# Third duo's self-attention scores moved behind the second's, into two other banks; the next tokens normalised ahead of the last two groups

**Profile.** One profiled execution on the slowest core, in us unless ns is written; L12 is line 12 of the kernel. 1 busy time (PEld: TensorE's weight loads), 2 busy tenths in 40 slices (PEclk: granted clock), 3 DMA queues, 4 the chain that ended last, 5 costly groups with the idle time before them and its releaser, 6 DMA issues.

```text
span 2717.2 us, 64345 instructions
## 1 busy us (share of the span) xinstructions
PE 2661.8 (98%) x24290; PEld 2294.3 (84%) x24290; DVE 1697.6 (62%) x6361; ACT 1270.3 (47%) x4171; POOL 1172.8 (43%) x1452
## 2 busy tenths in 40 slices
PE   8889999999999999999999999999999999999988
PEld 7768888888888888888888888888888888888876
DVE  3547666666566576576566665665765766666654
ACT  3335545444454454455454444544544544544442
POOL 2434544445445345445345454443454443444432
PEclk9899999999999999999999999999999999999999
DMA  6353533344433425435336344336344344233320
GB/s 207 124 173 117 167 98 136 111 139 157 156 93 141 142 87 195 126 114 164 95 112 188 96 157 151 93 113 210 97 145 133 103 133 141 94 99 97 117 69 5
DMA packets 178841, 346.00 MB, mean 127 GB/s; under 512 B 18333, under 2 KB 142822, under 8 KB 169446
## 3 DMA queue, kind: packets, MB, share of 16 engines
q1 hardware_dynamic: 168454, 195.08, 24.9%
q0 software_dynamic: 10080, 146.81, 14.9%
HBM read 303.18 MB, written 38.67 MB: 126 GB/s over the span
## 4 chain that ended last, share of the span: by engine, by line
PE 89%; DVE 6%; issue 2%; POOL 2%; ACT 0%; DMA 0%; DVEq 0%; SPq 0%; POOLq 0%; ACTq 0%
PE proj L732 20%; PE sum L1102 16%; PE score L732 12%; PE proj L752 9%; PE sum L752 7%; PE sum L732 6%; PE score L945 3%; PE proj L1123 3%; PE sum L969 3%; PE tr L956 2%; POOL rstd L629 1%; PE tr L1102 1%; DVE prob L1770 1%; DVE pT L1788 1%; PE score L1060 1%
## 5 line engine op out<-in xcount | busy, mean ns | idle before, releaser
L682 POOL TENSOR_TENSOR prob<-prob,rtotal 128x375 f32<-128x375 f32 x672 | 545.6, 812 | 544.2 <-DVE rtotal L1779 543.1
L1188 ACT ACTIVATE prob<-prob,negmax 128x375 f32<-128x375 f32 (+1 forms) x686 | 418.1, 609 | 344.7 <-DVE negmax L1770 318.0
L1102 PE MATMUL sum<-pT,ctx 32*128 32x224 f32 (+1 forms) x4608 | 474.8, 354 | 0.9 <-DVE qcT L1760 0.9
L1102 PE MATMUL tr<-pT,ctx 32*128 32x224 f32 (+1 forms) x4608 | 474.8, 354 | 0.0
L1102 PEld LDWEIGHTS sum<-pT,ctx 32*128 32x128 f32 (+1 forms) x4608 | 424.7, 185 | 32.9 <-issue 18.6
L1102 PEld LDWEIGHTS tr<-pT,ctx 32*128 32x128 f32 (+1 forms) x4608 | 424.6, 185 | 0.0
L1770 DVE CUSTOM_DVE_ANT_0 prob<-score,cbias 128x375 f32<-128x375 f32 x672 | 353.1, 525 | 100.3 <-PE score L732 100.1
L732 PE MATMUL score<-ctx_parts,qc_high 128*128 128x376 f32 x1344 | 368.1, 355 | 11.8 <-DVE negmax L1770 9.7
L1788 DVE STREAM_TRANSPOSE pT<-prob 128x384 f32<-128x384 f32 x672 | 374.1, 560 | 0.3 <-issue 0.3
L636 POOL TENSOR_TENSOR prob<-prob,rtotal 112x448 f32<-112x448 f32 x192 | 178.4, 930 | 411.5 <-DVE rtotal L1628 408.2
L1285 ACT ACTIVATE prob<-prob,negmax 112x112 f32<-112x112 f32 x768 | 287.2, 376 | 102.8 <-DVE negmax L1646 100.0
(11 more groups left out here) (318 smaller groups left out, 5306.8 us busy)
## 6 DMA issues: line engine op xcount, KB each, us to landing
w_vq_parts<-sa_v_parts POOLq DMA_DIRECT2D x24, 2048.0 KB, 8.9
w_kf<-ff_w SPq DMA_DIRECT2D x48, 1024.0 KB, 6.6
w_kf_parts<-sa_k_parts POOLq DMA_DIRECT2D x23, 2048.0 KB, 9.1
w_vq_parts<-sa_q_parts POOLq DMA_DIRECT2D x23, 2048.0 KB, 8.7
ctx<-ctx SPq DMA_DIRECT2D x192, 176.0 KB
stage<-sa_kv SPq DMA_DIRECT2D x24, 512.0 KB, 3.9
sa_v_parts<-stage_parts SPq DMA_DIRECT2D x12, 1024.0 KB, 5.1
sa_q_parts<-stage_parts SPq DMA_DIRECT2D x12, 1024.0 KB, 4.9
```

The lines of the kernel that those rows point to most:

```text
L682: pool.tensor_tensor(row, row, rtotal[:, G * SG + i:G * SG + i + 1].broadcast_to([P, S2]), ALU.mult).then_inc(prob_ready, 1)
L1102: ins = pe.matmul(bank[:, 0:HT * R], ctx4[keys_of, m // (HALVES // NB), j, :], pT[keys_of, m % 2, :, j * R:(j + 1) * R], start=j == 0, sto ...
L1188: act.activation(o, i, ACT.Exp, bias=negmax[0:rows, col:col + 1], scale=scale, accum_out=total[0:rows, col:col + 1]).then_inc(exp_ready, 1)
```

**Starting point.**

| | before |
|---|---|
| median of three runs (lowest to highest) | 2717.49 us (2716.77 to 2717.88) |
| the profiled execution: its own time, its span | 2719.05 us, 2717.2 us |
| TensorE matmul busy | 2661.8 us, 98% of the span |
| TensorE weight load busy | 2294.3 us, 84% |
| VectorE busy | 1697.6 us, 62% |
| ScalarE busy | 1270.3 us, 47% |
| GpSimd busy | 1172.8 us, 43% |
| mean granted clock of TensorE | 0.994 of full speed |

**Reference program.**

```python
def step(t, p):                       # six layers, t is 8 x 112 x 256
    tn = _ln(t, norm_g, norm_b)
    t = _mha(tn, tn, skv, sq, sow, sob, tgt_mask) + t      # self-attention, 16 heads of 64
    tn = _ln(t, norm_g, norm_b)
    t = _mha(src, tn, ckv, cq, cow, cob, src_mask) + t     # cross-attention over 375 context rows
    tn = _ln(t, pg, pb)
    t = t + (jax.nn.relu(tn @ w1 + b1) @ w2 + b2)          # feed-forward, 256 -> 1024 -> 256
    return (t, None)
```

**Patch.** TensorE computes the third duo's scores (`self_scores(at, 2)`) directly behind the second's, ahead of the cross-attention's `out_rows`, into the banks proj0 and sum0. The fourth duo's scores take the place that the third's had, and the place in the feed-forward where the fourth's stood is left empty. VectorE and ScalarE take the third duo's maxima and exponentials behind the second's; one pair of increments after the maxima of groups 4 and 5 hands proj0 and sum0 back. In the feed-forward VectorE takes the averages of the next tokens behind the first hidden chunk and normalises them ahead of the last; GpSimd computes their deviations ahead of groups 6 and 7. The counters are moved to match.

```diff
+    THIRD_FILLS = {"proj0": V2 + QC_FILLS + HC + CV_FILLS, "sum0": SUM_Q + HALF + QC_FILLS + HALVES}
+    SCORE_BANKS = ("score0", "score1")
+    THIRD_BANKS = ("proj0", "sum0")
...
@@ GpSimd
-                    for g in range(4, 7):
+                    for g in range(4, 6):
                         normalise_group(at, g)
                     for i in range(NB):
                         inverse_deviation(at)
-                    normalise_group(at, 7)
+                    for g in range(6, SG):
+                        normalise_group(at, g)
@@ TensorE
-            def self_scores(at, duo):
+            def self_scores(at, duo, names=SCORE_BANKS):
 
                 b, c = heads_of(duo)
-                pe.wait_ge(negmax_ready, at.at("negmax", at.self_0 + 2 * duo))
+                if names == SCORE_BANKS:
+                    pe.wait_ge(negmax_ready, at.at("negmax", at.self_0 + 2 * duo))
+                else:
+                    for name in names:
+                        fill(at, name)
...
                     if not final:
                         self_scores(at, 1)
+                        self_scores(at, 2, THIRD_BANKS)
                     weights("c_o")
                     out_rows(at, [oT[:, c, :] for c in range(HC)], [c_o[:, c, :] for c in range(HC)], written=2,
                              slots=OUT_SLOTS)
...
                         if b == 1 and not final:
-                            self_scores(at, 2)
+                            self_scores(at, 3)
                             self_transposes(at, 2)
                             self_transposes(at, 3)
...
-                    chunked(at, f_1, tnT, range(FC // 2))
-                    if not final:
-                        self_scores(at, 3)
-                    chunked(at, f_1, tnT, range(FC // 2, FC))
+                    chunked(at, f_1, tnT, range(FC))
@@ ScalarE
                     if not final:
+                        for name in THIRD_BANKS:
+                            at.next(name)
                         self_exponentials(at, 2)
                         self_exponentials(at, 3)
+                        self_exponentials(at, 4)
+                        self_exponentials(at, 5)
                         self_probabilities(at, 0)
                         self_probabilities(at, 2)
...
                     for c in range(0, FC, 2):
                         if c < FC // 2 and not final:
-                            self_exponentials(at, 4, range(c, c + 2))
+                            self_exponentials(at, 6, range(c, c + 2))
                         chunk(at, hT[:, c, :], T2, ACT.Relu, bias=f_b1[:, c:c + 1])
-                        if final:
-                            continue
-                        if c < FC // 2:
-                            self_exponentials(at, 5, range(c, c + 2))
-                        else:
-                            self_exponentials(at, 6, range(c - FC // 2, c - FC // 2 + 2))
+                        if c < FC // 2 and not final:
+                            self_exponentials(at, 7, range(c, c + 2))
                     if final:
                         break
-                    self_exponentials(at, 7)
@@ VectorE
                     if not final:
                         self_maxima(at, 2)
                         self_maxima(at, 3)
+                        self_maxima(at, 4)
+                        self_maxima(at, 5)
                         self_reciprocals(at, 2)
+                        dve.wait_ge(negmax_ready, at.at("negmax", at.self_0 + 6))
+                        for name in THIRD_BANKS:
+                            dve.sem_inc(taken[name], 1)
...
                     if not final:
-                        self_maxima(at, 4)
+                        self_maxima(at, 6)
                         attended(at, 1)
-                        self_maxima(at, 5)
+                        self_maxima(at, 7)
...
+                    self_reciprocals(at, 4)
+                    self_reciprocals(at, 5)
                     hidden(1)
-                    self_reciprocals(at, 4)
+                    both_averages(at, next_tokens)
                     hidden(3)
-                    self_reciprocals(at, 5)
-                    self_maxima(at, 6)
+                    self_reciprocals(at, 6)
+                    self_reciprocals(at, 7)
                     hidden(5)
-                    self_maxima(at, 7)
+                    normed(at, next_tokens, tn_next)
                     hidden(7)
-                    self_reciprocals(at, 6)
-                    both_averages(at, next_tokens)
-                    self_reciprocals(at, 7)
-                    normed(at, next_tokens, tn_next)
```

More of the change, by code:

```diff
@@ L125, in attention_layers @@
     BEFORE_SUMS = {"sum0": SUM_Q + HALF + QC_FILLS, "sum1": SUM_Q + HALF + QC_FILLS, "tr0": QC_FILLS, "tr1": QC_FILLS}
-    MAIN = {"proj0": V2 + QC_FILLS + HC + CV_FILLS + 1 + FC // 2 + 1, "proj1": FF_OUT + 1, "score0": QC_FILLS + (SG + NT) // 2,
-            "score1": QC_FILLS + (SG + NT) // 2, "tr0": QC_FILLS + HALVES + SG // 2, "tr1": QC_FILLS + HALVES + SG // 2,
-            "sum0": SUM_Q + HALF + QC_FILLS + HALVES + DUOS // 2, "sum1": SUM_Q + HALF + QC_FILLS + HALVES + 1 + DUOS // 2 + 1,
+    THIRD_FILLS = {"proj0": V2 + QC_FILLS + HC + CV_FILLS, "sum0": SUM_Q + HALF + QC_FILLS + HALVES}
+    SCORE_BANKS = ("score0", "score1")
+    THIRD_BANKS = ("proj0", "sum0")
+    MAIN = {"proj0": V2 + QC_FILLS + HC + CV_FILLS + 1 + 1 + FC // 2 + 1, "proj1": FF_OUT + 1, "score0": QC_FILLS + (SG + NT) // 2 - 1,
+            "score1": QC_FILLS + (SG + NT) // 2 - 1, "tr0": QC_FILLS + HALVES + SG // 2, "tr1": QC_FILLS + HALVES + SG // 2,
+            "sum0": SUM_Q + HALF + QC_FILLS + HALVES + 1 + DUOS // 2, "sum1": SUM_Q + HALF + QC_FILLS + HALVES + 1 + DUOS // 2 + 1,
             "stats": 3, "tn": 3 * NB, "resid": 3, "negmax": SG + NT, "exp": SG + NT,
@@ L944, in self_scores @@
                         rows = slice(h * D, (h + 1) * D)
-                        ins = pe.matmul(banks[f"score{h}"][0:S, n * S:(n + 1) * S], qT[rows, c + n, b * S:(b + 1) * S],
+                        ins = pe.matmul(banks[names[h]][0:S, n * S:(n + 1) * S], qT[rows, c + n, b * S:(b + 1) * S],
                                         kT[rows, c + n, b * S:(b + 1) * S], start=True, stop=True)
                         if n == G - 1:
-                            done(ins, f"score{h}")
+                            done(ins, names[h])
             def self_transposes(at, g):
@@ L1639, in self_maxima @@
                 name = f"score{k % 2}"
+                filled = at.score_0 + k // 2 + 1
+                if at.part == MAIN_LOOP and g // 2 == 2:
+                    name = THIRD_BANKS[g % 2]
+                    filled = THIRD_FILLS[name] + 1
+                elif at.part == MAIN_LOOP and g // 2 == 3:
+                    filled -= 1
                 if g >= PROBS:
                     gate(ready[f"tr{g % 2}"], at.at(f"tr{g % 2}", at.tr_0 + (g - PROBS) // 2 + 1))
-                gate(ready[name], at.at(name, at.score_0 + k // 2 + 1))
+                gate(ready[name], at.at(name, filled))
                 for h in range(G):
```

**Forecast.** The prediction took TensorE, busy for 98% of the span, to bound the kernel, so only its idle stretches count, 23 times each. Its terms: 2717.5 - 12 + 23 + 5 = 2733.5, about 2734 us, range 2722 to 2746 us.

**Outcome.** The edit cost 0.64% of the run time.

| | before | after |
|---|---|---|
| median (lowest to highest), 4 runs each | 2717.68 us (2716.77 to 2718.51) | 2735.09 us (2733.58 to 2735.99) |
| ratio to before, 95% interval | | 1.0064 (1.0046 to 1.0081) |
| span of the profiled execution | 2717.2 us | 2733.4 us |

What follows compares the result with a forecast made beforehand.

Steps and rivals of the forecast that it cites:

- The size of the stop: Cross-attention's out_rows: terms 4 and 5 wait for VectorE's release of proj0, TensorE stands about 1.0 us, +23 us.
- The gain from the next tokens: Between the halves of the feed-forward's output: tokens normalised earlier bring back 0.5 of 0.72 us idle, -12 us.
- The missed term: Hidden chunks: without the fourth duo's scores, loads wait for ScalarE to empty proj0, 0.2 us more, +5 us.
- the premise that moving work costs nothing: Whole kernel: TensorE's work is neither added nor removed, so only its idle stretches count, 23 times each.
- The strongest way to the other side: At out_rows: proj0 released before term 4 is due, or stop absorbed; about 2701 us; faster by over 0.2%: chance 0.08.

**Why the prediction was right in its time, and which term missed.**

**The main cause.** The changed kernel is slower because `out_rows`, the cross-attention's output product, waits for an eviction it does not need. It takes the number of proj0's fills from the running count and reckons back two. The third duo's scores now put one more fill of proj0 in front of it, so its fifth and sixth terms wait until VectorE hands back the scores of that duo. With that one count corrected, and nothing else changed, the kernel fell from 2735.09 to 2707.66 us, and the stretch from the first batch's loads to the second's from 4.42 to 3.33 us.

**The size of the stop** was forecast at 1.0 us in each of 23 iterations, +23 us. It is 1.09 us, +24.9 us. The forecast was built from what was on the page before: a burst of scores of about 1 us, four groups of maxima at 0.78 us from a known start, eight terms of known length. Two small errors nearly cancelled: from the start of the second duo's scores the output begins after 1.76 us against 2.0 reckoned, since the third duo's scores cost 0.79 us only, and the release comes after 4.54 us against 4.7. The forecast's own two times, a release at 1216.3 and a term due at 1215.4, are 0.9 us apart, which is 21 us; it was rounded up to 1.0. The Trainium skill's page "TensorE: Matmul & The Clock Gate", section "Step-by-step: what each phase is for", says that "The MATMULs themselves stay in program order"; the trace agrees, as no later product filled the 1.21 us for which the loads stood.

**The gain from the next tokens** was forecast at 0.5 of the 0.72 us for which loads stood idle between the halves of the feed-forward's output, -12 us. It is 0.49 us, -11.4 us. The tokens' move alone, on the kernel before, gave all of it: 2704.89 us. In the changed kernel 0.34 us of it hangs on that move (with the tokens' work put back last it took 2743.06 us), and 0.15 us comes with the duos' move already, which takes one reciprocal out of VectorE's way to the tokens.

**The missed term** is the hidden chunks: "I estimate 0.2 us more: +5 us". The wait itself came as forecast: with the fourth duo's scores gone from between the chunks the loads stand idle for 0.53 us in place of 0.28, +0.25 us. What failed is the premise that moving work costs nothing, so that only idle stretches count. From its first load to the next one a burst of scores took 0.97 us ahead of a chunk; behind another duo it adds 0.79 us, 0.18 us less. So the two places together gave +0.07 us, +1.5 us for the kernel, a third of what was forecast.

**What was not foreseen** is +2.0 us in the cross-attention's stretch, where only a few iterations are longer: in the changed kernel four of 22 took 57.89 to 58.32 us against 57.57 to 57.63 in the rest. They are as long with the count corrected and with the tokens put back, and absent with the tokens' move alone, so this goes with the moved duos. In all four the loads wait longer, or once more, for VectorE's maxima of the cross-attention's scores; what delays VectorE stays open. These 2.0 us and the 1.9 us by which the stop is larger made up for the 3.5 us that the hidden chunks fell short, which is why the total of 2735.09 us stands 1 us from the forecast 2734 us; that closeness owes something to chance, the mechanism and the rough size of the two large terms do not.

**The strongest way to the other side**, that the release comes before the fifth term is due, would have given about 2701 us. It needed a release at least 1 us earlier, and it never came: the stop is between 1.05 and 1.40 us in every iteration read. With the wait on that release taken away the time was 2707.66 us, above the 2701 us, since 0.49 of the 0.72 us came back and the +1.5 and +2.0 us stayed.

**What the duos' move brings by itself.** With the count corrected it takes 2707.66 us with both parts of the change, against 2704.89 us with the tokens' move alone; the intervals of the two ratios overlap (0.9952 to 0.9978 and 0.9938 to 0.9968). Moving the third and fourth duo brought nothing. By the stretches it costs 1.5 us in the hidden chunks and scores and 2.0 us in the cross-attention, near the 2.8 us between the two times.

**What to carry to other kernels.**

Where a helper works out what to wait for from a running count ("the fills so far, less two"), any new fill put in front of the call changes what it waits for, silently, and always to something later. The output stays right, so only the trace tells: look for a run of loads that is newly cut in two, and ask whether the engine that ended the wait had anything to do with the operands. When two changes are made at once, time each alone: here the tokens' move gave 12 us and the duos' move, with its needless wait, took 30 us.

**What the runs showed of the hardware.**

- A burst of sixteen 64-row score loads costs by what stands next to it. Behind a product with 128 rows its first load waited 0.28 to 0.33 us; from its first load to the next 128-row product's were 0.97 us; directly behind another such burst it added only 0.79 us. In the second burst each load of the lower rows starts within 0.01 us of its partner's of the upper rows. The Trainium skill's page "TensorE: Matmul & The Clock Gate", section "The mechanism", says that weight loads overlap matmuls in flight "only when row_grp differs", and the trace bears this out only in part: no gap stands between two bursts on alternating halves, but loads of full-row products run ahead as well. In the kernel before, the loads of the second batch's product start at 1215.92, 0.21 us before its own first matmul, and the first batch's matmuls, which fill all rows too, last until 1216.30 by the earlier trace rows:

```profile
1215.92 3.42 PEld L752 LDWEIGHTS proj<-c_o,oT 128*112 128x112 f32 x16
...
1216.13 3.62 PE L752 MATMUL proj<-c_o,oT 128*112 128x256 f32 x16
```
- The stop is not the same in every iteration. The stretch is 4.38 to 4.40 us in 19 of 22 and 4.55, 4.58 and 4.73 us in three. In the longest VectorE began its maxima 0.84 us after its last work in place of 0.49 us, with the same instructions ahead of it. The same three iterations stand out in the kernel with the next tokens' work put back, so it is no chance of one execution. In one of the four long cross-attention stretches VectorE starts a transposition 0.21 us late, with nothing in the profile that it waits for. What delays VectorE there stays open.
